# Another call order at the end of a linear attention and in the two layers behind it, in an eight-core decoder kernel

## The diff under test

In TensorE's list both sums of squares stand ahead of both output products; 10 dummies in place of 14 follow; then in the attention over the context and in the last layer each sequence's steps stand closer together, with single dummies between them; the last dummies go. ScalarE computes silu(1) ahead of the squares, loads its table of exponentials ahead of the first copy, and turns sequence 0 ahead of the exponential of sequence 1. VectorE has both mean squares right after both gatings, and the first normalised rows two adds earlier. GpSimd takes the powers ahead of the biases.

```diff
@@ -552,13 +552,13 @@
             g_rms(0)
             g_rms(1)
             ln(L_M,0)
+            ln(L_M,1)
             bias(L_M,0,"m_bo")
-            ln(L_M,1)
             bias(L_M,1,"m_bo")
+            ln(L_F,0)
             bias(L_F,0,"f_b")
+            ln(L_F,1)
             bias(L_F,1,"f_b")
-            ln(L_F,0)
-            ln(L_F,1)
 
         @block.scalar
         def _(act):
@@ -883,15 +883,15 @@
             g_values(0)
             g_silu(0)
             g_values(1)
+            g_silu(1)
             g_squares(0)
-            g_silu(1)
             g_squares(1)
+            exp_ln_table()
             copy_T(L_M,0)
-            exp_ln_table()
             copy_T(L_M,1)
             m_exp(0)
+            m_turned(0)
             m_exp(1)
-            m_turned(0)
             m_turned(1)
             copy_T(L_F,0)
             copy_T(L_F,1)
@@ -1415,27 +1415,28 @@
             keep_warm(0)
             g_attend(1)
             g_sum(0)
+            g_sum(1)
             g_out(0)
-            g_sum(1)
             g_out(1)
-            keep_warm(14,4)
+            keep_warm(10,4)
             ln_T(L_M,0)
+            keep_warm(1)
+            m_scores(0)
             ln_T(L_M,1)
-            m_scores(0)
+            keep_warm(1)
             m_scores(1)
             m_turn(0)
+            keep_warm(1)
+            m_attend(0)
             m_turn(1)
-            m_attend(0)
+            keep_warm(1)
             m_attend(1)
+            keep_warm(3)
+            ln_T(L_F,0)
             keep_warm(1)
-            keep_warm(2)
-            keep_warm(1)
-            keep_warm(0)
-            ln_T(L_F,0)
+            f_out(0)
             ln_T(L_F,1)
-            f_out(0)
             f_out(1)
-            keep_warm(2)
 
         @block.vector
         def _(dv):
@@ -1939,19 +1940,19 @@
             attended(0)
             attended(1)
             gated(0)
+            gated(1)
             mean_square(0)
-            gated(1)
+            mean_square(1)
             g_add(0,0)
             g_add(0,1)
             g_add(0,2)
-            mean_square(1)
             g_add(0,3)
             ln_stats(L_M,0)
             g_add(1,0)
             g_add(1,1)
+            ln_apply(L_M,0)
             g_add(1,2)
             g_add(1,3)
-            ln_apply(L_M,0)
             ln_stats(L_M,1)
             ln_apply(L_M,1)
             m_lowest(0)
```

## The computation

```python
    # end of _L1_attn_ref: o is the output of the linear attention, 4 heads of 128 values
    o = o * jax.lax.rsqrt(jnp.mean(o * o, axis=-1, keepdims=True) + EPS) * rms_w
    gate = jax.nn.silu(x @ Wg.T)
    return o.reshape(B, N, DV) * gate @ Wout.T
...
    # _L1_xattn_ref: one head over the context
    scores = jnp.where(input_padding_mask[:, None, None, :], -jnp.inf, jnp.einsum('nhqd,nhkd->nhqk', Q, K))
    attn = jax.nn.softmax(scores, axis=-1)
    out = jnp.einsum('nhql,nhld->nhqd', attn, V)          # V is the context itself
    return out @ Wo.T + bo
...
    # _L1_ffn_ref: w_ternary is -1, 0 or 1
    out = jnp.einsum('bsd,od->bso', input, w_ternary * alpha) + bias
...
    x = x + _L1_attn_ref(_layernorm(x), ...)
    x = x + _L1_xattn_ref(_layernorm(x), ctx_1024, mask, ...)
    x = x + _L1_ffn_ref(_layernorm(x), ...)
```

## Baseline

| | us |
|---|---|
| time, median of 3 | 177.29 (176.6 to 177.46) |
| span of the profiled execution, slowest core (core 2, mean clock 0.903) | 181.5 |
| span of cores 4 to 7 (clock 0.971 to 0.980) | 173.5, 173.3, 175.2, 173.6 |
| TensorE / VectorE / ScalarE / GpSimd busy, share of core 2's span | 94% / 64% / 50% / 45% |

### One profiled run, no edit

How to read it: one execution, slowest core, us unless ns; L and a number is a source line. 1 busy time by engine, 2 the same in 40 slices (tenths; PEclk the granted TensorE clock), 3 DMA queues, 4 the chain that set the end, 5 groups by cost and what they waited for, 6 DMA issues and landing times.

```text
span 181.5 us, 3408 instructions; the slowest of 8 cores (173.3 to 181.5 us)
## 1 busy us (share of the span) xinstructions
PE 171.4 (94%) x1162; PEld 151.6 (84%) x1162; DVE 116.1 (64%) x354; ACT 91.0 (50%) x236; POOL 81.9 (45%) x115
## 2 busy tenths in 40 slices
PE   7999999979999999899999979999999999999684
PEld 7987997765898997699989969999888588988473
DVE  4346827583897555359959999876851792575162
ACT  2016783546899651783467648664133672301610
POOL 3309103943575422397668869993200040144032
PEclk9999999975999999999999999888888888888768
DMA  5999999998105930000000000000000000000001
GB/s 146 202 307 326 325 324 349 346 321 271 39 5 143 218 122 0 0 0 4 0 2 0 4 0 0 0 5 0 0 0 4 0 0 0 2 4 0 0 0 60
DMA packets 4241, 16.00 MB, mean 88 GB/s; under 512 B 1120, under 2 KB 1536, under 8 KB 3200
## 3 DMA queue, kind: packets, MB, share of 16 engines
q1 hardware_dynamic: 3936, 15.72, 28.1%
q10 hardware_dynamic: 288, 0.07, 0.2%
HBM read 15.53 MB, written 0.26 MB: 87 GB/s over the span
## 4 chain that ended last, share of the span: by engine, by line
PE 83%; DVE 5%; POOL 4%; ACT 4%; issue 3%; DVEq 0%; ACTq 0%; POOLq 0%
PE PS L903 21%; PE PS L1211 15%; PE PS L910 7%; PE PS L1090 5%; PE PS L1239 5%; PE PS L972 4%; PE PS L1070 4%; PE PS L1226 4%; PE PS L1051 3%; PE PS L1351 2%; POOL on_chip_halves L482 2%; PE PS L963 2%; PE PS L1318 2%; PE PS L917 2%; PE PS L1327 1%
## 5 line engine op out<-in xcount | busy, mean ns | idle before, releaser
L1211 PE MATMUL PS<-on_chip_halves 128*128 128x256 f32 x258 | 36.3, 293 | 0.0
L1211 PEld LDWEIGHTS PS<-on_chip_halves 128*128 128x128 f32 x258 | 33.7, 199 | 0.6 <-issue 0.3
L482 POOL TENSOR_TENSOR on_chip_halves<-on_chip_e_gu,on_chip_halves 128x512 fp32r<-128x512 f32 x16 | 22.0, 1375 | 6.7 <-ACT on_chip_halves L674 6.4
L570 ACT ACTIVATE on_chip_xnT<-PS 128x256 f32<-128x256 f32 x12 | 4.6, 384 | 28.7 <-PE PS L917 25.6
L411 POOL TENSOR_TENSOR on_chip_ln_rs<-on_chip_ln_varsb,on_chip_mhalf 128x1 f32<-128x1 f32 x12 | 6.8, 568 | 25.6 <-DVE on_chip_ln_varsb L1450 25.5
L1768 DVE SCALAR_TENSOR_TENSOR on_chip_X<-PS,on_chip_comb_sb,on_chip_X 128x256 f32<-128x256 f32 x34 | 14.8, 476 | 0.5 <-PE PS L1226 0.2
L1239 PE MATMUL PS<-on_chip_halves 128*128 128x256 f32 x90 | 13.8, 295 | 1.2 <-POOL on_chip_halves L487 1.2
L1750 DVE TENSOR_TENSOR on_chip_work<-PS,on_chip_work 128x256 f32<-128x256 f32 (+1 forms) x22 | 9.2, 420 | 7.9 <-ACT on_chip_work L774 7.8
L1239 PEld LDWEIGHTS PS<-on_chip_halves 128*128 128x128 f32 x90 | 12.4, 205 | 1.4 <-POOL on_chip_halves L487 1.4
L774 ACT ACTIVATE on_chip_work<-PS 128x256 f32<-128x256 f32 (+1 forms) x22 | 8.3, 379 | 10.4 <-PE PS L1211 10.1
L487 POOL TENSOR_TENSOR on_chip_halves<-on_chip_e_dn,on_chip_halves 128x256 fp32r<-128x256 f32 x15 | 11.9, 797 | 0.5 <-ACT on_chip_halves L683 0.5
(11 more groups left out here) (204 smaller groups left out, 396.2 us busy)
## 6 DMA issues: line engine op xcount, KB each, us to landing
on_chip_e_gu<-e_gu SPq DMA_DIRECT2D x4, 1024.0 KB, 24.6
on_chip_e_dn<-e_dn SPq DMA_DIRECT2D x4, 512.0 KB, 26.5
on_chip_s_gu<-s_gu SPq DMA_DIRECT2D x1, 1408.0 KB, 18.2
on_chip_aw<-aw SPq DMA_DIRECT2D x2, 512.0 KB, 7.6
on_chip_xw<-xw SPq DMA_DIRECT2D x1, 1024.0 KB, 11.7
on_chip_mw<-mw SPq DMA_DIRECT2D x1, 1024.0 KB, 17.4
on_chip_late<-l_vg SPq DMA_DIRECT2D x1, 1024.0 KB, 8.1
on_chip_s_dn<-s_dn SPq DMA_DIRECT2D x1, 768.0 KB, 21.2
```

Source lines behind the costliest of these rows:

```text
L482: gp.tensor_tensor(half_of(wgu_low[b % NW], b), gate_up_of(b), half_of(wgu_high[b % NW].bitcast(F32), b), ALU.subtract).then_inc(S["w_low" ...
L1211: m = pe.matmul(ps, half_of(w[b % NW], b)[:, g, c, :], x[:, c, :, :].rearrange("p t k -> p (t k)"), start=(i == 0), stop=(i == len(steps) ...
```

## On the chip

Slower: a run takes 1.2% more time than it did.

| | us |
|---|---|
| before, undisturbed executions | 176.42 to 177.46 |
| changed, undisturbed executions | 178.01 to 179.15 |
| ratio changed / before | 1.0115, 95% interval 1.0077 to 1.0152 |
| span of the profiled execution, slowest core (core 2) | 177.1 |

The change makes the kernel 1.15% slower, about 2.0 us (0.0115 x 177); the medians, 176.95 and 178.76 us, lie 1.8 us apart. A core is called undisturbed where it came to the changed stretch at clock 1.00.

The account below looks back on a forecast made before the run. The prediction took a chain of short steps on TensorE, VectorE, ScalarE and GpSimd to bound the kernel, with no engine full. Its terms, +0.9 - 0.8 + 0.4 = +0.5 us on 177.29, gave 177.7 us, range 176.4 to 179.0.

Parts of the forecast that it names:

- my sum: Whole kernel: +0.9 - 0.8 + 0.4 = +0.5 us on 177.29, so 177.7 us.
- "no change": Whole kernel: a time within 0.5% of before, chance 0.48; slower by over 0.5% had 0.35, faster 0.17.
- VectorE's adds start about 0.9 us later: End of the linear attention: sequence 1's ones-products (1.03 us) go ahead of the output product, delaying VectorE's stretch about 0.9 us.
- no engine is full: Changed stretch: a chain of short steps on TensorE, VectorE, ScalarE and GpSimd bounds the kernel; no size given.
- The length of VectorE's stretch: End of the linear attention: length hardly changes, since the mean square it loses sat in a gap between dependent adds.
- TensorE's clock, in the sum, stays as it was: Whole changed stretch: the sum +0.9 - 0.8 + 0.4 has no term for a clock fall.
- the way to a slower end: Last products: a clock dip to 0.55 moved onto them nearly doubles their 1.89 us, giving 179.5 us; no separate chance.
- The attention over the context gets 0.8 us shorter: Second normalisation to first add: sequence 0's attend no longer waits for sequence 1's exponential and turn, about 0.8 us less.
- The last layer ends 0.4 us later: Last layer: sequence 0's product (half of 1.89) stands ahead of sequence 1's transpose (0.44), so about 0.4 us later.
- The earlier table load and the fewer dummies bring nothing: ScalarE's load is off this core's path; fewer dummies before the first transpose gain nothing, as VectorE ends later than they do.

## Looking back

### Why the prediction was wrong

I predicted 177.7 us, within 0.5% of before. It came out 1.15% slower, about 2.0 us. The direction of my sum (+0.5 us, which makes 177.8 and not 177.7) was right, its size was not, and the most likely class was "no change", at 0.48.

**The main cause of the measured outcome is that both sums of squares stand ahead of both output products at the end of the linear attention.** Everything behind waits for them, and on most cores the clock falls there. With only this part put back the kernel took 176.97 us beside 176.48 before, ratio 1.0027 (0.9995 to 1.0060), in place of 1.0115 with the whole change. With only the last layer's order put back it was 178.06 us, 1.0085 (1.0048 to 1.0122), and with both put back 176.41 us beside 176.63, 1.0015 (0.9962 to 1.0068).

Point by point:

- *VectorE's adds start about 0.9 us later, since the sums of sequence 1 stand before the output product.* The mechanism was right. Without a clock fall the first add started 5.62 us after the attend products of the linear attention, before 4.48: 1.14 us, a little more than forecast. I had begun with "no engine is full"; but here TensorE's records filled 4.97 of the 5.00 us from 150 to 155 on core 5 before, so what is put in front goes straight onto what stands behind.
- *The length of VectorE's stretch, from the first add to the end of the second normalisation, hardly changes.* It grew by 0.28 us (7.63 to 7.91 where the clock stayed). The normalisation itself took 0.80 us in place of 0.41, since GpSimd's bias add now ran beside it; with GpSimd's order put back alone it took 0.41 us again and ended 0.39 us earlier. I had GpSimd's new order down as free and did not look at what it would run beside. The other 0.11 us came back, most likely by the earlier place of the first normalisation, which no run parts.
- *TensorE's clock, in the sum, stays as it was.* This is the step that failed in kind: a term that the sum put at nothing. I had the fall only as the way to a slower end, and put it at the last products. It came at the output products of the linear attention: two runs of eight one-column products with a wait of 0.35 us between them, and then a granted clock of 0.50. On six of eight cores the 16 output products took 5.25 or 5.39 us, on the two others 3.70, and before twice 1.97. On a typical core the second normalisation then ended 14.41 us after the attend products, on cores with the clock kept 13.53: 0.9 us. Over all profiled kernels with this order and one-column products, 22 of the 34 cores that came there at clock 1.00 lost it. With the sums apart it was none of 26, so the order brings the fall. With both sums together but 128 columns wide it was none of 6, at the same busy time and the same wait; beside 4 falls in 10 in the runs on the same chip that makes the narrow products the likely cause, and no more.
- *The attention over the context gets 0.8 us shorter.* Right on a core whose clock stays there: from the end of the second normalisation to the layer's first add 3.88 us became 3.12, and to its second add 5.18 became 4.43. Counted from the normalisation's start, as I had counted, it was 4.29 and 3.92, since the normalisation was slower. It failed on the two cores that kept the clock until then and lost it here for nearly 7 us: 6.37 us to the second add, and the last add at 24.83 us. One of them is the slowest core of the profiled execution (177.1 us). Why this fall is longer than in the kernel before (3.4 us there) stays open.
- *The last layer ends 0.4 us later.* The mechanism was right, the term mis-sized: 4.13 us became 4.93, so 0.8. I counted half of the pair's 1.89 us for each product and no time for TensorE to start. Each product alone took 1.10 us, which is 0.31 us over the pair, and each began 0.15 us after the copy it waited for. Transpose and copy now lie open between the two, 0.79 us (170.19 to 170.98), and only 0.30 us of it comes back by the earlier start of the first product (1.80 us after the second add of the layer before it starts, with the old order 2.10). With this order put back the stretch took 4.12 us.
- *The earlier table load and the fewer dummies bring nothing.* No run undid them alone, so this stays untested.

In sum, with the clock kept: 1.4 us at the end of the linear attention (13.53 - 12.11, of which 0.28 in VectorE's stretch), -0.75 and +0.8 behind, so 1.5 us where I had 0.5; and about 0.9 us more where the clock falls at the output products. So about 1.0 us of the miss lies in sizes (0.24 in the later start, 0.28 in VectorE's stretch, 0.05 in the attention over the context, 0.4 in the last layer), and the rest, about 0.5 us by subtraction, goes with the clock. The last adds came at 23.77 us on a core with such a fall against 21.42 or 21.93, 1.8 to 2.35 us later, and the time went up by 2.0. How the time alone divides between waiting and clock is not shown: the kernel with wide sums has no time to compare, and on three of its six undisturbed cores a later fall cost 1.0 us again.

### What to carry to other kernels

Putting equal steps of two sequences together also puts together the products that give TensorE little to stream, and everything behind them waits for both. Here the first add came 1.14 us later by waiting alone. Look at which wide products stood between the narrow ones, and at the first consumer that they delay. An order that puts a product between two transposes leaves the second copy open between the products: here the pair's 1.89 us became twice 1.10 and a gap of 0.79. Before a call of GpSimd moves, see which VectorE instruction will start beside it. And read the clock on every core: a core that kept it at one place lost it at a later one here, and the time is that of the slowest.

### What the runs showed of the hardware

- Eight one-column products against a 128-row weight took 1.02 us, eight of 128 columns 1.13 us. Behind the first the clock fell on 22 of 34 cores, behind the second on none of 6, which on so few cores can still be chance.
- The fall is not the same on all cores of one execution: in the changed kernel it began 4.2 to 5.2 us after the attend products on six cores (on one of them inside the second run of one-column products) and lasted about 3.4 us, and came not at all there on two, which then had a later and longer one (nearly 7 us at 0.50, the last add at 24.83 and 24.84 us). Why one core falls and another doesn't stays open.
- A GpSimd tensor-tensor add of 128x256 that began 0.06 us before a VectorE tensor-scalar operation of 128x256 made it 0.80 us long in place of 0.41; the add itself kept its 0.72. The Trainium skill ("SBUF — State Buffer", section "Who interferes with whom") has the two engines share a port pair; a VectorE instruction in a mode that reads by both ports, which `tensor_scalar` can enter, contends for it, and whoever issues first holds it for a whole instruction while the other "fully blocks". The trace agrees that they collide. By the rows, the VectorE operation ended 0.14 us after the add (162.86 and 162.72), sooner than a full wait and then 0.41 would give (163.13), though GpSimd's recorded spans are rough. And in the last layer a like operation, which began 0.51 us into such an add, took 0.36 us, where the same operation of sequence 0, with no such add beside it, took 0.34:

```profile
168.18 0.72 POOL L420 TENSOR_TENSOR on_chip_X<-on_chip_X,on_chip_rows 128x256 f32<-128x256 f32 x1
...
168.69 0.36 DVE L1913 TENSOR_SCALAR on_chip_xn<-on_chip_X,on_chip_ln_mv 128x256 f32<-128x256 f32 x1
```

A full wait for the add's recorded end (168.90) and then 0.34 would have ended at 169.24; it ended at 169.05. So by these rows only a start near that of the add costs the VectorE operation much.
